# Patch embedding in three products of high and low halves, and two weight loads moved behind the gathered text rows

### Which function is being tuned?

```python
patches = x.reshape(Bx, C, Hp, p, Wp, p).transpose(0, 2, 3, 1, 4, 5).reshape(Bx, -1, 768)
h = einsum('bnp,dp->bnd', patches, W) + b            # 16 x 36 rows, 768 -> 256, f32
h = concatenate([h, (weight_l @ weight_r)[x_txt]], axis=1)   # 16 x (36 + 32) rows
h = h + attention(layernorm(h))                      # 16 heads, gated linear recurrence
h = h + moe(layernorm(h))                            # 8 experts, top 2
```

### Which lines change?

The first two steps of c = 0 stay f32. The other 20 products are each replaced by three F32R products: low half of the weight by high half of the patches, high by low, high by high. Eight blocks (weight for two steps, or patches for two steps) are split in the order of SPLITS: ScalarE copies a block to F32R (high), VectorE subtracts that from the block (low), and TensorE waits for the low half. The halves lie over buffers that are used later. TensorE's program now runs all six steps of c = 1 before the text rows are transposed; before, the step k = 4 stood between that transposition and the text product, and k = 5 after it. On the queue of SyncE the loads of wot and wo now wait until the text rows are gathered.

```diff
--- before.py
+++ after.py
@@ -103,6 +103,9 @@
 COMB = ((0, 2), (2, 4), (4, 6), (6, 8), (8, 9))
 TURNED = (1, 3, 5, 7)
 UNROLL = 2 * XG
+PLAIN = 2
+W_PARTS = ((0, 2), (2, 4), (4, 6))
+SPLITS = (("w", 0), ("w", 1), ("p", 0, 1), ("w", 2), ("p", 0, 2), ("p", 1, 0), ("p", 1, 1), ("p", 1, 2))
 BY_ACT = 3
 assert (NB - 6) % UNROLL == 0
 
@@ -198,6 +201,7 @@
         cursor[0] = max(cursor[0], start_w + E * WF * 4)
         start = cursor[0]
         u_g = sb("u_g", [P, TOK])
+        at_pt = cursor[0]
         U = sb("U", [P, TOK])
         invU = sb("invU", [P, TOK])
         qraw = sb("qraw", [P, TOK])
@@ -205,8 +209,13 @@
         ln_end = cursor[0]
         qA = [sb(f"qA{i}", [P, TOK]) for i in range(2)]
         vt = [sb(f"vt{i}", [P, VT, VW]) for i in range(2)]
+        at_wt = cursor[0]
         pb = [sb(f"pb{i}", [P, 2, max(PW)]) for i in range(2)]
         pb_end = cursor[0]
+        pthi = nc.alloc_sbuf_tensor_at("pthi", [P, 2, PC, HB * NP], F32R, offset=at_pt)
+        ptlo = nc.alloc_sbuf_tensor_at("ptlo", [P, 2, PC, HB * NP], F32R, offset=start_w)
+        wthi = nc.alloc_sbuf_tensor_at("wthi", [P, PC, D], F32R, offset=at_wt)
+        wtlo = nc.alloc_sbuf_tensor_at("wtlo", [P, PC, D], F32R, offset=at_wt - VT * VW * 4)
         start_hi = (nc.sbuf_usable_end - E * WF * 4) // 32 * 32
         assert pb_end <= start_hi
         w2hi = nc.alloc_sbuf_tensor_at("w2hi", [P, E, WF], F32R, offset=start_hi)
@@ -349,6 +358,7 @@
         s_wr, s_btok, s_wo, s_wg = sem("s_wr"), sem("s_btok"), sem("s_wo"), sem("s_wg")
         s_const = sem("s_const")
         s_gt_mm, s_gt = sem("s_gt_mm"), sem("s_gt")
+        s_ehi, s_elo = sem("s_ehi"), sem("s_elo")
         s_patch_mm, s_text_mm, s_emb, s_txt = sem("s_patch_mm"), sem("s_text_mm"), sem("s_emb"), sem("s_txt")
         s_hturn, s_mom1, s_std, s_shift1, s_xn, s_xturn = (
             sem(n) for n in ("s_hturn", "s_mom1", "s_std", "s_shift1", "s_xn", "s_xturn"))
@@ -429,6 +439,7 @@
             sp.dma_start(wraw[0][:], w_attn[0, :, 0:WA + 1]).then_inc(s_wload[0], 16)
             sp.dma_start(wv[:], w_v[0]).then_inc(s_wv, 16)
             sp.dma_start(wraw[1][:], w_attn[1, :, 0:WA + 1]).then_inc(s_wload[1], 16)
+            sp.wait_ge(s_gath, 16 * G)
             sp.dma_start(wot, w_ot).then_inc(s_wot, 16)
             for m in range(DC):
                 o = m * (P + E)
@@ -533,9 +544,16 @@
                     for i, (k0, k1) in enumerate((PIECES, LATER)[c]):
                         if k == k0:
                             pe.wait_ge(s_emb_in[c][i], (32, 16)[c])
+                    if c or k >= PLAIN:
+                        pe.wait_ge(s_elo, SPLITS.index(("p", c, k // 2)) + 1)
                     for m in range(DC):
-                        last = pe.matmul(ps[:, 4 * c + m, 0:HB * NP], wtok[:, k, m * P:(m + 1) * P],
-                                         pt[:, c, k, :], start=(k == 0), stop=(k == PC - 1))
+                        cols, dst = slice(m * P, (m + 1) * P), ps[:, 4 * c + m, 0:HB * NP]
+                        if c == 0 and k < PLAIN:
+                            pe.matmul(dst, wtok[:, k, cols], pt[:, c, k, :], start=(k == 0), stop=False)
+                        else:
+                            pe.matmul(dst, wtlo[:, k, cols], pthi[:, c, k, :], start=(k == 0), stop=False)
+                            pe.matmul(dst, wthi[:, k, cols], ptlo[:, c, k, :], start=False, stop=False)
+                            last = pe.matmul(dst, wthi[:, k, cols], pthi[:, c, k, :], start=False, stop=(k == PC - 1))
                 if k == PC - 1:
                     last.then_inc(s_patch_mm, 1)
 
@@ -764,11 +782,9 @@
             embed_patches(0, (0, 1))
             gate_means()
             embed_patches(0, (2, 3, 4, 5))
-            embed_patches(1, (0, 1, 2, 3))
+            embed_patches(1, (0, 1, 2, 3, 4, 5))
             turn_gathered()
-            embed_patches(1, (4,))
             embed_text(0)
-            embed_patches(1, (5,))
             pe.wait_ge(s_own, 1)
             normed_tiles()
             first_half()
@@ -1172,6 +1188,22 @@
 
             act.wait_ge(s_const, 4)
             load_table(ACT.Sqrt)
+
+            def split_input(n):
+
+                kind, *at = SPLITS[n]
+                if kind == "w":
+                    k = slice(*W_PARTS[at[0]])
+                    for i in ((0, 1), (2,), (3,))[at[0]]:
+                        act.wait_ge(s_emb_in[0][i], 32)
+                    act.activation(wthi[:, k], wtok[:, k], ACT.Copy).then_inc(s_ehi, 1)
+                else:
+                    c, k = at[0], slice(*W_PARTS[at[1]])
+                    act.wait_ge(s_emb_in[c][at[1] + 1 - c], (32, 16)[c])
+                    act.activation(pthi[:, c, k], pt[:, c, k], ACT.Copy).then_inc(s_ehi, 1)
+
+            for n in range(len(SPLITS)):
+                split_input(n)
             act.wait_ge(s_btok, 16)
             embed_patches(0)
             embed_text(0)
@@ -1435,6 +1467,19 @@
                 if hp < HP - 1:
                     mask(hp - 1, 3)
 
+            def split_input(n):
+
+                kind, *at = SPLITS[n]
+                dve.wait_ge(s_ehi, n + 1)
+                if kind == "w":
+                    k = slice(*W_PARTS[at[0]])
+                    dve.tensor_tensor(wtlo[:, k], wtok[:, k], wthi[:, k].bitcast(F32), ALU.subtract).then_inc(s_elo, 1)
+                else:
+                    c, k = at[0], slice(*W_PARTS[at[1]])
+                    dve.tensor_tensor(ptlo[:, c, k], pt[:, c, k], pthi[:, c, k].bitcast(F32), ALU.subtract).then_inc(s_elo, 1)
+
+            for n in range(len(SPLITS)):
+                split_input(n)
             centre_gate()
             dve.wait_ge(s_gt_mm, 1)
             dve.tensor_copy(gT[:], ps[:, 7, :]).then_inc(s_gt, 1)
```

### What does the profiler show before the change?

The page is one execution under the profiler, slowest core; times in us unless marked ns, Lnnn a source line. Parts: engine busy times, 40 slices in busy tenths (PEclk is TensorE's granted clock), DMA queues, the critical chain, the costliest instruction groups (busy, mean ns, idle before and its releaser), DMA issues.

```text
span 335.3 us, 8032 instructions
## 1 busy us (share of the span) xinstructions
PE 318.0 (95%) x2819; PEld 296.1 (88%) x2820; DVE 196.3 (59%) x413; ACT 144.7 (43%) x332; POOL 157.9 (47%) x227
## 2 busy tenths in 40 slices
PE   7898999999999999999999999998889999999994
PEld 6667998999999999999999887887889999999883
DVE  2047378658748775786978422878864464444241
ACT  1148654253353623434234254512544745556531
POOL 4981217133331331314111797675836666666551
PEclk9999999999999999999999999999999999999999
DMA  6991006105003060000000001304777786787386
GB/s 163 306 293 50 2 2 206 47 16 191 3 0 111 2 233 4 2 2 0 3 3 2 0 2 45 148 31 131 236 223 206 206 252 208 219 245 207 118 267 203
DMA packets 18469, 38.45 MB, mean 115 GB/s; under 512 B 2753, under 2 KB 9922, under 8 KB 18306
## 3 DMA queue, kind: packets, MB, share of 16 engines
q1 hardware_dynamic: 16002, 31.43, 30.6%
q0 software_dynamic: 2432, 6.56, 5.9%
HBM read 32.60 MB, written 5.37 MB: 113 GB/s over the span
## 4 chain that ended last, share of the span: by engine, by line
PE 83%; DVE 6%; issue 3%; DMA 3%; SPq 1%; POOL 1%; ACT 1%; DVEq 0%; POOLq 0%
PE ps L956 11%; PE ps L523 8%; PE ps L697 8%; PE ps L713 7%; PE ps L785 7%; PE ps L525 7%; PE ps L524 7%; PE ps L677 3%; PE ps L969 3%; PE ps L971 3%; PE ps L970 3%; PE ps L678 3%; PE ps L679 3%; PE ps L537 2%; DMA pt<-patches 2%
## 5 line engine op out<-in xcount | busy, mean ns | idle before, releaser
L1410 DVE RECIPROCAL invU<-U 128x272 f32<-128x272 f32 x32 | 57.8, 1829 | 0.0
L523 PE MATMUL ps<-xnhi,wlo 128*128 128x272 f32 x192 | 57.6, 300 | 0.0
L1826 POOL TENSOR_TENSOR qA<-qraw,invU 128x544 f32<-128x544 f32 x16 | 22.5, 1403 | 72.9 <-DVE invU L1410 37.9
L525 PE MATMUL ps<-xnhi,whi 128*128 128x272 f32 x192 | 55.3, 288 | 0.0
L524 PE MATMUL ps<-xnlo,whi 128*128 128x272 f32 x192 | 55.3, 288 | 0.0
L956 PE MATMUL ps<-xt,w 128*128 128x128 f32 x384 | 47.1, 276 | 1.2 <-DVE xt L1686 0.7
L956 PEld LDWEIGHTS ps<-xt,w 128*128 128x128 f32 x384 | 45.0, 192 | 1.9 <-issue 1.8
L1417 DVE TENSOR_TENSOR pb<-ps,causal 128x592 uint32<-128x592 uint32 (+3 forms) x32 | 27.4, 856 | 25.7 <-PE ps L697 25.5
L1260 ACT ACTIVATE hr<-ps,b 128x128 f32<-128x128 f32 x96 | 27.4, 369 | 23.5 <-PE ps L956 22.7
L785 PE MATMUL ps<-wo,oT 128*128 128x264 f32 x144 | 36.5, 393 | 0.5 <-ACT oT L1141 0.5
L523 PEld LDWEIGHTS ps<-xnhi,wlo 128*128 128x128 f32 x192 | 36.1, 188 | 0.8
(11 more groups left out here) (238 smaller groups left out, 656.7 us busy)
## 6 DMA issues: line engine op xcount, KB each, us to landing
w<-w SPq DMA_DIRECT2D x32, 512.0 KB, 4.1
wraw<-w_attn SPq DMA_DIRECT2D x8, 384.5 KB, 3.5
yin<-yrows SPq DMA_DIRECT2D x8, 256.0 KB, 3.7
pt<-patches SPq DMA_DIRECT2D x5, 288.0 KB, 6.5
wv<-w_v SPq DMA_DIRECT2D x4, 256.0 KB, 2.9
oT<-w_ot SPq DMA_DIRECT2D x1, 1024.0 KB, 11.2
wo<-w_o SPq DMA_DIRECT2D x2, 512.0 KB, 10.8
b<-b SPq DMA_DIRECT2D x1, 1024.0 KB, 5.0
```

The costliest lines, as they stand in the source:

```text
L523: pe.matmul(dst, slo, mhi[n], start=(i == 0), stop=False)
L525: last = pe.matmul(dst, shi, mhi[n], start=False, stop=(i == len(pairs) - 1))
L1410: dve.reciprocal(invU[:, g * GT:(g + 1) * GT], U[:, g * GT:(g + 1) * GT]).then_inc(s_a, 1)
```

### How long did it take before?

| | before |
|---|---|
| time, median of 3 runs | 337.15 us (336.72 to 337.28) |
| time of the profiled execution | 337.07 us |
| its span | 335.3 us |
| TensorE busy | 318.0 us (95%) |
| VectorE, ScalarE, GpSimd busy | 196.3, 144.7, 157.9 us |
| patch products (line 537), busy | 12.7 us, 48 matmul records |
| TensorE idle before those, for the DMA of patches | 2.6 us |
| TensorE busy in 5.5-12 us, 12-22 us, 22-35 us | 3.94, 10.00, 10.66 us |
| granted TensorE clock in all 40 slices | 9 tenths or more |

### What was expected?

The start-up chain was taken to bound the kernel to about 35 us: a later start eats the products' saving, the text's row adds 3.2 us, and the first row tile comes at 23.5 instead of 21.2 us; 339.4 us, range 337.8 to 340.8.

### Did it help?

Slower: a run takes 2.6% more time than it did.

The changed kernel took 345.91 us (median, 344.80 to 349.08), beside 337.42 us of the kernel before: 1.0259 times as long, with a 95% interval of 1.0219 to 1.0299. The prediction was 339.4 us, with a range to 340.8 us. The execution that was profiled is one of the slower ones, 348.94 us, so its span of 347.1 us shows 11.8 us more than that of before, where the medians show 8.5 us.

A forecast was written before the change was run, and what follows sets the result against it.

The forecast's parts named there:

- Start of the products: At start-up, splitting the last piece's blocks on ScalarE and VectorE starts TensorE some 2.1 us later, near 13.95 us.
- Pace of the products: In the patch embedding, three F32R products take 0.39 us instead of 0.51 us; the 16 behind the wait save 1.9 us.
- The text's order: Before the first row tile, text transposition, copy gT, text product and move to hT now stand in a row, 3.2 us.
- The loads that were moved: At start-up, the delayed loads of wot and wo are not needed until later and hold nothing up.
- the way to a faster kernel: Last patch pieces land about 3 us earlier, covering splits and text's wait; 0.7 us saved, 336.4 us; chance of faster 0.08.
- Everything behind the start-up as before: Behind the start-up TensorE is nearly always busy, so the start-up's loss of about 2.3 us moves everything after it.

The follow-up runs named there:

- the waits alone: The changed kernel with 72 more instructions of satisfied waits in TensorE's program, 25 before the third patch piece and 47 before the fourth: 343.34 us.

### Why was the prediction wrong?

The main cause of the measured 8.5 us is not the work that was added: TensorE stands still in two places, for the new splits and at a branch far behind them, and its clock falls after that. Of the 11.8 us in the profiled execution the later start, the text's order and the saving of the products together make 2.9 us (2.3 + 1.9 - 1.4); the low clock of the start-up makes 2.8 us, the standstill at the branch 2.9 us, and the low clock behind it 3.3 us. How the 8.5 us between the medians divide wasn't measured term by term; without the standstill at the branch the changed kernel's median was 343.34 us instead of 345.91 us, and with the clock of the start-up kept up as well 341.8 us.

- **Start of the products: right.** Forecast was that splitting the last blocks into halves moves TensorE's start from 11.85 to near 13.95 us; it was 14.19 us. ScalarE took 0.64 us for a block of 512 elements a partition, VectorE 0.69 us each for the two blocks.
- **Pace of the products: the step that failed first.** Three F32R products were priced at 0.39 us in place of 0.51 us, and the 16 replaced ones behind the wait were to save 1.9 us. At full clock they saved 1.4 us: 8.03 us in f32, 6.61 us in 48 F32R products of 0.138 us. The larger error was that the clock didn't stay full. While TensorE stood still for 2.78 us ahead of the splits, its granted clock fell to 0.50, the 1.2 GHz level, until about 20.3 us, and half of the products came every 0.24 us. They took 9.37 us, 1.34 us more than f32 had taken. With TensorE kept busy on constants in those waits the clock stayed at 1.00, and the products took 6.61 us, 2.76 us less. This shows that the standing still, and not the F32R products or the transfers, lowered the clock. The kernel before, which stood for 1.57 us at the same place, kept its full clock. The Trainium skill (TensorE: Matmul & The Clock Gate, HAM oscillation — how this bites in real kernels) has the same effect: a wait for data throttles the clock, and the next group of products starts slow. The trace agrees, 0.24 against 0.13 us. The prediction had counted the longer wait and not asked what it does to the clock.
- **The text's order: right, its exact size partly by luck.** Forecast was a row of 3.2 us from the last patch product to the first turned tile; it was 3.19 us. The text product took 1.15 us instead of 0.94 us, and the gaps between the four links came to some 0.2 us instead of 0.5 us. With 72 more instructions in both, the kernel took 341.37 us in the old order and 343.34 us in the new one, in two sessions in which the kernel before took 337.86 and 336.90 us.
- **The loads that were moved: nothing seen.** No wait on them stands in the chain of the start-up. Nor did the patches come some 3 us earlier for it, which was the way to a faster kernel: ScalarE began on the last piece of the first half at 12.01 us, where TensorE had begun on it at 11.85 us. Undoing that move alone wasn't tried.
- **Everything behind the start-up as before: the step that failed second.** The prediction carried 2.3 us of the start-up through to the end. At the end of attention TensorE jumps over 320 instructions. With 45 more instructions ahead of that branch it stood there for 3.47 us instead of 0.52 us, and in the profiled execution the clock then fell to 0.50, and the rest took 3.3 us longer. The cause is the position of the branch in TensorE's program, and this is shown: the kernel before with nothing but 45 instructions of satisfied waits added stood for 3.93 us at the branch and took 342.78 us; the changed kernel with 72 more such instructions stood for 0.61 us and took 343.34 us instead of 345.91 us. That TensorE waits there for code to be fetched is inferred, not shown.

With both taken away, clock and standstill, the profiled execution of the changed kernel took 340.51 us, inside the range of the prediction, though that kernel's median was 341.8 us. So the terms that the forecast had came out about right together, 2.3 us against 2.9 us, with the saving 0.5 us too large; what it didn't have, the low clock and the standstill at the branch, made the rest of the 11.8 us.

What stays open is how the low clock spreads over executions. Those of the changed kernel lie between 344.8 and 349.1 us with a mean granted clock of 0.975 to 0.995, and only one was looked into. Nor is it known when exactly a standstill lowers the clock: with the waits alone TensorE stood for 3.04 us ahead of the third piece's products and kept its full clock, while in the run with the text's order put back, without them, the clock fell behind a wait of 2.44 us at that place. The 1.3 us by which the median with both taken away lies above its profiled execution are open too.

### What carries over to other kernels?

A saving on TensorE that is paid for with a new wait ahead of it has to be priced at both clocks: here the wait cost 2.3 us and the lower clock after it 2.8 us, more than the 1.4 us that the products gave. Where an engine jumps over code, any change of its program's length ahead of the jump can bring in or take away a standstill of 3 us; when two kernels are compared, look at the first instruction behind each branch before anything is put down to the change. An engine's independent work is worth most between a product and the one that needs its copied result: moving two patch steps out of such a gap cost about 1.6 us, by an estimate from the timelines.

### What did the runs show of the hardware?

- Satisfied waits aren't free: with 72 instructions of them in TensorE's program the first F32R product behind the fourth piece began at 15.80 us instead of 14.19 us.
- The position of one branch decided 3 us: standstill of 3.47 to 3.93 us with it at instruction 3,983 (three kernels), 0.5 to 0.6 us at 3,938 (one) and at 4,055 (three).
- After the standstill at the branch the clock fell in each of the three kernels that had one, in the profiled executions, and took 2.1 to 3.9 us behind it.
